# A two-layer decoder on one core: Fourier attention staged by single batch, and the routed block with indirect row transfers

### Which function is being tuned?

```python
# first block: Fourier attention, 16 heads of 32
q, kv = fft(heads(x @ W_q.T)), fft(heads(x @ W_kv.T))
q, kv = q / norm(q), cumsum(kv / norm(kv), axis=rows)
x = layernorm(x + real(ifft(q * kv)) @ W_o.T)
...
# last block: per batch, the 12 best of 100 rows (B*12 = 192 rows, S) go through a transformer layer
scores = h @ w_router
idx = sort(top_k(scores, 12)); sel = h[b, idx]; pos = idx
y = rms_norm(sel, ln1_w)
q, k, v = rope(y @ wq + bq, pos), rope(y @ wk + bk, pos), y @ wv + bv   # 16 heads, 8 kv heads, 128 wide
x1 = sel + softmax(causal(q @ k.T)) @ v @ wo
m = rms_norm(x1, ln2_w)
processed = x1 + (silu(m @ w_gate) * (m @ w_up)) @ w_down               # inner width 2048
g = sigmoid(scores[idx])
x = layernorm(h + h.at[idx].set(g * processed + (1 - g) * sel))
```

### What was edited?

The Fourier stage is unrolled over single batches, and up to five are under way at once. All input goes straight into X by 16 transfers issued at the start. PE turns batch s-2's values, turns input s+1, projects s, sums s-1, projects out s-2, and turns the result of s-3. The masked-attention stage scores each batch's rows as it ends it, and stores the finished rows in `homes`. The routed stage takes its 192 rows, and the rope tables, by indirect transfers. All 16 batches are normalised as if no row were taken, and written out; VectorE does it during the q, k and gated-layer products. Heads go in pairs, one pair's output projection stands between the next pair's products, and the down projection between the gated layer's. Taken rows are normalised by themselves, and overwrite theirs in the output by two indirect transfers.

```diff
 stage_fft_attention, PE:
-            with eng.Fori(0, PAIRS) as it:
-                for par in range(2):
-                    (turn x) ; for par: (project) ; (run_sums) ; (turn val) ; (output) ; (turn new)
+            turn_x(0)
+            for s in range(B + 3):
+                if 0 <= s - 2 < B:
+                    turn_val(s - 2)
+                if s + 1 < B:
+                    turn_x(s + 1)
+                if s < B:
+                    project(s)
+                if 0 <= s - 1 < B:
+                    run_sums(s - 1)
+                if 0 <= s - 2 < B:
+                    output(s - 2)
+                if s >= 3:
+                    turn_new(s - 3)
 stage_masked_attention, VectorE, finish(b):
+                eng.tensor_tensor(prod[:, :], yb, router[:, :], ALU.mult)
+                eng.drain()
+                eng.tensor_reduce(g.score[:, b:b + 1], prod[:, :], AX.X, ALU.add)
 its transfers:
+            def store(b):
+                eng.wait_ge(s_xsaved, b + 1)
+                eng.dma_start(g.homes[b * T:(b + 1) * T, :], X[:, b, :]).then_inc(s_stored, 16)
 stage_routed_block, PE:
-            for c in range(C):
-                for b in range(B):
-                    mm = eng.matmul(PS[:, c // 2, at:at + TAKEN], X[:, b, c * P:(c + 1) * P], pick[:, b, :], ...)
+            for t in range(2):
+                mm = eng.matmul(PS[0:HALF, 5, 2 * t:2 * t + 2], pick[:, 8 * t:8 * t + 8, :]..., places[:, :], ...)
...
+            scores(0)
+            for G in range(KV_HEADS + 1):
+                if G + 1 < KV_HEADS:
+                    scores(G + 1)
+                if G < KV_HEADS:
+                    turn(2 * G)
+                    turn(2 * G + 1)
+                if G >= 1:
+                    project(2 * G - 2)
+                    project(2 * G - 1)
+                if G < KV_HEADS:
+                    values(2 * G)
+                    values(2 * G + 1)
...
-            for b in range(B):
-                eng.matmul(PS[0:T, b % 4, :], pick_T[:, b, :], block_out[:, b // 8, :], ...).then_inc(s_sc, 1)
 VectorE: the scoring of 16 batches goes; in the loop of 12 q and k units:
+                measure(u)
...
+                renew(u)
 and at the end, in place of 16 batches:
+            for t in range(2):
+                eng.scalar_tensor_tensor(mix[:, t, :], PS[0:HALF, 4 + t, :], gate[:, t:t + 1], mix[:, t, :], ALU.mult, ALU.add)
+                ...
+                eng.bn_aggr(stats2[:, t, 6:8], stats2[:, t, 0:6]).then_inc(s_var2, 1)
 GpSimd:
+            for t in range(2):
+                eng.indirect_dma_start(xr[:, t, :], None, g.homes[:, :], bass.IndirectOffsetOnAxis(row_ids[:, t:t + 1], 0)).then_inc(s_xr[t], 16)
+            for t in range(2):
+                eng.indirect_dma_start(cs[:, t, :], None, g.d["cos_sin"][:, :], ...).then_inc(s_cs, 16)
...
+            for t in range(2):
+                eng.indirect_dma_start(g.out..., bass.IndirectOffsetOnAxis(row_ids[:, t:t + 1], 0), mix[:, t, :], None).then_inc(s_wr2, 16)
```

More of the change, by code:

```diff
@@ new lines, in _ @@
+            for n in range(8):
+                m = n % C
+                w_in, s_in = ((wq_in, s_wq), (wkv_in, s_wkv))[n // C]
+                if m == 0:
+                    eng.wait_ge(s_in, 32 if n == 0 else 16)
+                for c in range(C):
+                    mm = eng.matmul(PS[:, n, c * P:(c + 1) * P], w_in[:, m, c * P:(c + 1) * P], dft[:, :], start=True, stop=True)
+                mm.then_inc(s_fold, 1)
+            eng.wait_ge(s_wo, 32)
+            for m in range(C):
+                eng.wait_ge(s_fold_dve if m % 2 else s_fold_act, m // 2 + 1)
+                eng.matmul(PS[:, m, :], idft[:, :], wo_in[:, m, :], start=True, stop=True).then_inc(s_fold, 1)
@@ new lines, in turn_x @@
+            def turn_x(b):
+                eng.wait_ge(s_x[b], 16)
+                if b == 0:
+                    eng.wait_ge(s_id, 16)
+                    eng.wait_ge(s_fold_act, C)
+                    eng.wait_ge(s_fold_dve, C)
+                else:
+                    eng.wait_ge(s_xTc, b)
+                    if b >= 5:
+                        eng.wait_ge(s_xTsaved, b - 4)
+                for c in range(C):
+                    mm = eng.transpose(PS[:, TURN, c * T:(c + 1) * T], X[:, b, c * P:(c + 1) * P], g.ident[0:T, 0:T])
+                mm.then_inc(s_xT, 1)
@@ new lines, in project @@
+            def project(b):
+                par = b % 2
+                eng.wait_ge(s_xTc, b + 1)
+                if b == 0:
+                    eng.wait_ge(s_fold_act, FOLDS // 2)
+                    eng.wait_ge(s_fold_dve, FOLDS // 2)
+                if b >= 2:
+                    eng.wait_ge(s_qn, b - 1)
+                for n, w in ((1, wkv_f), (0, wq_f)):
+                    for c in range(C):
+                        mm = eng.matmul(PS[0:T, 2 * par + n, :], xbT[:, par, c * T:(c + 1) * T], w[:, c, :], start=c == 0, stop=c == C - 1)
+                mm.then_inc(s_qk, 1)
@@ new lines, in run_sums, with turn_val @@
+            def run_sums(b):
+                if b == 0:
+                    eng.wait_ge(s_tri, 16)
+                else:
+                    eng.wait_ge(s_val, b)
+                eng.wait_ge(s_kn, b + 1)
+                eng.matmul(PS[0:T, CUM, :], tri[:, :], kn[:, b % 2, :], start=True, stop=True).then_inc(s_cum, 1)
+            def turn_val(b):
+                eng.wait_ge(s_val, b + 1)
+                if b > 0:
+                    eng.wait_ge(s_vTc, b)
+                for c in range(C):
+                    mm = eng.transpose(PS[:, VT, c * T:(c + 1) * T], val[:, b % 2, c * P:(c + 1) * P], g.ident[0:T, 0:T])
+                mm.then_inc(s_vT, 1)
@@ new lines, in output, with turn_new @@
+            def output(b):
+                eng.wait_ge(s_vTc, b + 1)
+                if b > 0:
+                    eng.wait_ge(s_y, b)
+                for c in range(C):
+                    mm = eng.matmul(PS[0:T, OUT, :], valT[:, b % 2, c * T:(c + 1) * T], wo_f[:, c, :], start=c == 0, stop=c == C - 1)
+                mm.then_inc(s_o, 1)
+            def turn_new(b):
+                eng.wait_ge(s_new, b + 1)
+                eng.wait_ge(s_xTc, min(b + 5, B))
+                if b > 0:
+                    eng.wait_ge(s_xTsaved, b)
+                for c in range(C):
+                    mm = eng.transpose(PS[:, TURN, c * T:(c + 1) * T], X[:, b, c * P:(c + 1) * P], g.ident[0:T, 0:T])
+                mm.then_inc(s_nT, 1)
@@ L195, in _ @@
[L195 to L214, removed]
@@ new lines, in _, with take_x @@
+            for n in range(0, 8, 2):
+                w_f, m = (wq_f, wkv_f)[n // C], n % C
+                eng.wait_ge(s_fold, n + 1)
+                eng.activation(w_f[:, :, m * P:(m + 1) * P], PS[:, n, :].rearrange("p (c n) -> p c n", c=C), ACT.Copy).then_inc(s_fold_act, 1)
+            for m in range(0, C, 2):
+                eng.wait_ge(s_fold, 8 + m + 1)
+                eng.activation(wo_f[:, m, :], PS[:, m, :], ACT.Copy).then_inc(s_fold_act, 1)
+            def take_x(b):
+                eng.wait_ge(s_xT, b + 1)
+                if b >= 2:
+                    eng.wait_ge(s_qk, b - 1)
+                eng.activation(xbT[:, b % 2, :], PS[:, TURN, 0:C * T], ACT.Copy).then_inc(s_xTc, 1)
@@ new lines, in square, with norms, take_val @@
+            def square(b):
+                eng.wait_ge(s_qk, b + 1)
+                if b >= 2:
+                    eng.wait_ge(s_ss, b - 1)
+                eng.activation(sq[:, b % 2, :, :], PS[0:T, 2 * (b % 2):2 * (b % 2) + 2, :], ACT.Square).then_inc(s_sq, 1)
+            def norms(b):
+                eng.wait_ge(s_ss, b + 1)
+                inv_sqrt(eng, ss[:, b % 2, :, :], ss[:, b % 2, :, :]).then_inc(s_rn, 1)
+            def take_val(b):
+                eng.wait_ge(s_vT, b + 1)
+                if b >= 2:
+                    eng.wait_ge(s_o, b - 1)
+                eng.activation(valT[:, b % 2, :], PS[:, VT, 0:C * T], ACT.Copy).then_inc(s_vTc, 1)
@@ new lines, in take_new @@
+            def take_new(b):
+                eng.wait_ge(s_nT, b + 1)
+                eng.activation(XT[:, :, b * T:(b + 1) * T], PS[:, TURN, 0:C * T].rearrange("p (c t) -> p c t", c=C), ACT.Copy).then_inc(s_xTsaved, 1)
+            take_x(0)
+            for s in range(B + 3):
+                if 0 <= s - 2 < B:
+                    take_val(s - 2)
+                if s + 1 < B:
+                    take_x(s + 1)
+                if s < B:
+                    square(s)
+                if s >= 3:
+                    take_new(s - 3)
+                if s < B:
+                    norms(s)
@@ new lines, in _, with sums @@
+            for n in range(1, 8, 2):
+                w_f, m = (wq_f, wkv_f)[n // C], n % C
+                eng.wait_ge(s_fold, n + 1)
+                eng.tensor_copy(w_f[:, :, m * P:(m + 1) * P], PS[:, n, :].rearrange("p (c n) -> p c n", c=C)).then_inc(s_fold_dve, 1)
+            for m in range(1, C, 2):
+                eng.wait_ge(s_fold, 8 + m + 1)
```

(244 more changed lines are left out.)

489 lines of the change are left out of this document (183 added, 306 removed).

### What does the profiler show before the change?

The page is one execution under the profiler, slowest core; times in us unless marked ns, Lnnn a source line. Parts: engine busy times, 40 slices in busy tenths (PEclk is TensorE's granted clock), DMA queues, the critical chain, the costliest instruction groups (busy, mean ns, idle before and its releaser), DMA issues. The chain is left out here.

```text
span 3592.1 us, 58637 instructions
## 1 busy us (share of the span) xinstructions
PE 3127.7 (87%) x25074; PEld 1907.1 (53%) x25074; DVE 1157.3 (32%) x2403; ACT 850.3 (24%) x1655; POOL 473.4 (13%) x717
## 2 busy tenths in 40 slices
PE   6777689999998999999968999999599999938685
PEld 3223345555554467776645676666355555517461
DVE  2333112222223111101124655556314444463314
ACT  2111234444442011111112232222122222201210
POOL 0000000000001501111122222233100000000001
PEclk9777799999999999999987888788699999967696
DMA  1000102111001655555531000000200000030211
GB/s 47 9 9 9 67 24 71 48 48 41 18 15 38 186 170 188 188 188 180 177 85 72 2 2 2 2 2 2 75 17 26 18 26 26 10 154 7 88 47 37
DMA packets 56189, 217.62 MB, mean 61 GB/s; under 512 B 8396, under 2 KB 9717, under 8 KB 43141
## 3 DMA queue, kind: packets, MB, share of 16 engines
q1 hardware_dynamic: 44132, 190.75, 14.7%
q0 software_dynamic: 11808, 23.26, 3.5%
HBM read 170.14 MB, written 43.84 MB: 60 GB/s over the span
## 5 line engine op out<-in xcount | busy, mean ns | idle before, releaser
L818 PE MATMUL PS<-moe_rowsT,moe_wg 128*128 128x256 f32 x800 | 182.6, 381 | 28.1 <-issue 28.1
L1022 DVE TENSOR_TENSOR moe_hid<-PS,moe_sg 128x512 f32<-128x512 f32 x50 | 34.6, 691 | 498.0 <-ACT moe_sg L871 498.0
L505 ACT ACTIVATE ca_E<-PS 128x800 f32<-128x800 f32 (+1 forms) x192 | 159.7, 832 | 131.9 <-PE PS L409 129.9
L396 PE MATMUL PS<-ca_wv,ca_ctx 128*128 128x512 f32 (+1 forms) x384 | 188.5, 615 | 0.1
L818 PEld LDWEIGHTS PS<-moe_rowsT,moe_wg 128*128 128x128 f32 x800 | 150.0, 190 | 62.6 <-issue 44.4
L818 PE MATMUL PS<-moe_rowsT,moe_w 128*128 128x256 f32 x800 | 180.8, 379 | 0.0
L1790 PE MATMUL PS<-ma_wv,ma_ctx 128*128 128x512 f32 (+1 forms) x384 | 176.9, 604 | 0.8 <-DVE ma_V L1900 0.8
L830 PE MATMUL PS<-moe_w,moe_hid 128*128 128x512 f32 x400 | 175.8, 592 | 1.5 <-issue 1.5
L377 PE MATMUL PS<-ca_ctx,ca_wk 128*128 128x361 f32 x512 | 172.0, 479 | 2.4 <-DVE ca_QT L533 2.4
L1780 PE MATMUL PS<-ma_ctx,ma_wk 128*128 128x361 f32 x512 | 164.0, 473 | 0.7 <-ACT ma_QT L1857 0.7
L818 PEld LDWEIGHTS PS<-moe_rowsT,moe_w 128*128 128x128 f32 x800 | 152.0, 190 | 20.7
(11 more groups left out here) (432 smaller groups left out, 5286.2 us busy)
## 6 DMA issues: line engine op xcount, KB each, us to landing
moe_w<-in_moe_W SPq DMA_DIRECT2D x52, 1024.0 KB, 7.1
moe_wg<-in_moe_Wg SPq DMA_DIRECT2D x26, 1024.0 KB, 4.9
slots<-ca_zero SPq DMA_DIRECT2D x10, 1320.0 KB
moe_rows<-slots SPq DMA_DIRECT2D x25, 528.0 KB, 7.9
ca_ctx<-in_ctxT SPq DMA_DIRECT2D x16, 722.0 KB, 5.2
ma_ctx<-in_ctxT SPq DMA_DIRECT2D x16, 722.0 KB, 4.2
rb_w_a<-in_L_ffn_wq SPq DMA_DIRECT2D x1, 4096.0 KB, 15.1
rb_w_c<-in_L_ffn_wo SPq DMA_DIRECT2D x1, 4096.0 KB
```

Source lines behind the costliest of these rows:

```text
L396: mm = eng.matmul(PS[0:n, proj_bank(b, 8 + m), :], ctx[:, b % 2, c, at:at + n], wv[:, c, :], start=c == 0, stop=c == C - 1)
L505: eng.activation(E[0:n, o % 2, u % 3, :, :], PS[0:n, 4:8, 0:2 * T], ACT.Exp, scale=HEAD_X ** -0.5).then_inc(s_e, 1)
L818: mm = eng.matmul(PS[:, k, o * ROWS:(o + 1) * ROWS], w[:, par, c, h * P:(h + 1) * P], rowsT[:, i % 2, c, :], start=c == 0, stop=c == C - 1)
```

### How long did it take before?

| what | us |
|---|---|
| time, median of 3 | 3590.12 (3582.85 to 3592.49) |
| the profiled execution: own time / its span | 3594.24 / 3592.1 |
| Fourier stage: loading and folding weights / the eight pairs | 0 to about 26 / to 377 |
| routed stage, from its first transfer | 3189.6 to 3592.1 |
| - scores of the rows | 3198.2 to 3218.8 |
| - first q product | 3281.4 |
| - heads, first score product to output projection | 3337.1 to 3414.3 |
| - output projection / gated layer / down projection begin | 3414.3 / 3452.3 / 3499.0 |
| busy over the span: PE / VectorE / ScalarE / GpSimd | 3127.7 / 1157.3 / 850.3 / 473.4 |
| mean granted TensorE clock | 0.893 of full speed |

### What was predicted before the run?

It took two stages to wait on chains while PE idles or runs at a lowered clock, with PE the Fourier limit once unrolled. 3590 - 105 (Fourier) - 127 (routed, net) = 3358 us, between 3305 and 3420 with 8 chances in 10.

### Faster or slower?

New time over old: 0.9155, so faster.

The kernel took 3284.73 us (median of 4, 3282.92 to 3285.71) against 3587.39 us before: a ratio of 0.9155, with a 95% interval of 0.9140 to 0.9171. The two profiled executions, with spans of 3592.1 and 3283.9 us, differ by 308.2 us.

| stretch | before, us | after, us | gain | forecast gain |
|---|---|---|---|---|
| Fourier stage, to the next stage's first weight transfer | 376.7 | 236.9 | 139.8 | 105 |
| the four stages between | 2812.9 | 2813.1 | -0.2 | -4 |
| routed stage, to the chosen rows known | 52.8 | 12.5 | 40.3 | 36 |
| from there to the first q product | 39.0 | 23.7 | 15.3 | 21 |
| q, k, v | 55.7 | 54.9 | 0.8 | -3 |

The account below looks back on a forecast made before the run.

Parts of the forecast that it names:

- the 245 us for the Fourier stage: Fourier stage: sixteen batches plus filling and draining take about 245 us instead of 351.
- Fourier stage: PE becomes the limit and its clock rises: Fourier stage, unrolled: PE is the limit and its clock rises, at 13.5 us a batch; gain 105 us.
- Scores moved out, shorter ranking: Routed stage: scores go (20 us, plus most of the wait for constants) and ranking is shorter; about 36 us.
- the scoring in them: Masked attention: scoring and stores cost about 4 us, since PE is the limit there.
- The early norms: Routed stage: VectorE's early norms delay q and k by about 3 us.
- Fetch by indirect transfers: Routed stage, gather up to q: about 18 us instead of 39, gain 21, though competing with 12 MB of weights.
- the slow case of the forecast: Clock does not rise, routed products stay at 0.50, gathers queue behind all weights: near 3700 us; slower given chance 0.02.
- Heads and projection: Routed stage: heads in pairs with the projection between take about 76 us instead of 106, gain 30.
- The tail: Last norms: two tiles of taken rows and the indirect write take about 15 us instead of 62, gain 47.
- the transpose price: Fourier stage: a transpose costs 0.18 us, with 12 of them in a batch.

### Why was the prediction right in direction and too small?

The main cause of the gain is that PE no longer waits in the two rewritten stages: other batches, or other work of the same rows, stand between a product and its consumer. In the Fourier stage, which gave 140 of the 303 us, PE's idle time fell from 91.6 to 13.8 us, and its busy time from 257 to 201 us for the same products, as the granted clock went from 0.78 to 0.98. With the new stage's instructions put one batch after another, that stage ended at 514 us instead of 237, and the kernel took 3561.4 us, 277 more than with the change. That is more than the stage's gain, because the old order by pairs (377 us) had some overlap too. Of the rest, heads and projection gave 49 us in the same way; the tail's 57 us and the 40 us ahead of the fetch are work that was shortened or moved beside other work.

The step of the forecast that failed is the size of its terms, first of all the 245 us for the Fourier stage: the stage itself took 215 us and began 6 us earlier. The heads (76 us forecast, 57.8 measured) and the tail (15 and 8.7) failed the same way.

- **Fourier stage: PE becomes the limit and its clock rises. Right, and undersized**: 105 us gain forecast, 139.8 us measured; this is the largest miss. The term was 13.5 us a batch and, as what is left of 245, about 29 us of filling and draining. A batch took 12.7 us, 13 us less over the sixteen, since a transpose costs 0.09 us there; the 0.18 us came from a stretch of the old kernel at a clock of 0.50, and I had called it a price at full clock. From the first projection product to the end, the stage took 215 us, 16 x 12.7 and 11 more: filling and draining, for which I had no row, were 18 us too high. The earlier start of the projections, 22.05 us instead of 27.96, had no term at all.
- **How much of that is clock.** By the traces, 56 us are PE's shorter busy time, 78 us its shorter idle time, and 6 us the earlier start. With idle gaps of the old stage filled by products that nobody reads, and nothing else changed, its clock went from 0.77 to 1.00 and the stage got 33 us shorter, the kernel taking 3560.4 us; this is net of the filler's own cost, and so a lower bound of the clock's share. The Trainium skill, "TensorE: Matmul & The Clock Gate", section "HAM oscillation — how this bites in real kernels", says that waits between bursts of products can put the array back on its slower clock each time. The old stage's trace agrees: behind waits for the input of 2.2 and 0.8 us, eight instructions took 5.16 us and the next eight, of the same size, 3.60. Early input with the old order gave 25 us (3567.4 us). The two together took 3558.1 us and ended the stage only 1 us earlier than filler alone, as one filler of 3.1 us a pair then stood where no wait was left; so the shares don't add up exactly.
- **Scores moved out, shorter ranking: right**, 40 us against 36. The four stages between, with the scoring in them, took as long as before (2813.1 and 2812.9 us), though I had priced it at 4 us; VectorE's extra 1.8 us a batch did not lengthen them. The early norms, priced at 3 us of the q and k products, cost nothing there either (54.9 us against 55.7). No run tried the scoring and the ranking alone.
- **Fetch by indirect transfers: a little too high a hope**, 15 us against 21. The rows were in use 9.7 us after the issue while all transfer engines were busy with weights (374 GB/s over that stretch, busy share 1.00), and GpSimd then stood 7.5 us. What the slow case of the forecast had feared, a fetch queued behind all 12 MB of weights, did not come: at 374 GB/s they alone take over 30 us. The Trainium skill, "DMA: Bandwidth & Descriptors", section "SWDGE vs HWDGE vs iDMA", says that GpSimd's transfers and those of the sync engine go into different queues of each transfer engine, which takes them in turn; the 9.7 us agree with that, though no run tried it.
- **Heads and projection: right, and undersized**, 49 us against 30, with 4 more in the second norm. The 76 us forecast had no row behind them; a pair with its projection took 6.2 us, eight of them 50, and 8 us are their start and end. With the projection put back behind the heads the kernel took 3299.0 us; heads to gated layer then took 78.4 us instead of 62.7, so the projection between the pairs gave 16 us, and by subtraction from the 115.2 us of before the pairs gave 37.
- **The tail: right, and undersized, 57 us against 47.** It took 8.7 us and not 15, and the old one took 65.4 from the end of the down projection, where I had counted 62. With the whole batches' norms and writes moved back to the end the kernel took 3308.5 us, 24 more, so 24 us were hidden under products. The other 33 are left for a norm of 1.3 us a batch instead of 3.8: VectorE's scaling (0.48 us), its blend (0.75) and its wait for GpSimd's result (1.00) no longer stand in each batch.
- **The range failed** because its lower end of 3305 us allowed 53 us more than the forecast, while nearly all terms, the fetch apart, missed in the same direction. Fourier, heads with norm and the tail together were 67 us too small. Only the transpose price, 13 us, is traced to a cause; the other terms had been set without rows.

### What carries over to other kernels?

When a change fills PE's waits, price its products by rows at the full clock and check the clock of the very stretch a price comes from: here a transpose price read at half clock hid 13 us of the gain. Give filling, draining and the end a row too; set without one, they hid more than that. Where several such terms are cautious in the same way, widen the range on that side. Filling a wait only pays while the wait is there: the same filler gave 33 us in four waits, and cost an estimated 25 us once one of them was gone.

### What did the runs show that I had not expected?

- Work that nobody reads made a stage 33 us shorter: 14 products of 112 columns ahead of each wait raised the granted clock from 0.77 to 1.00. The waits it had lost it over were short, 0.6 to 3.0 us each.
- GpSimd stood 7.46 us between a 0.19 us operation and the next, with a drain between them, after it had issued four indirect transfers; the same two operations later stood 0.14 us apart (3199.57 and 3199.90). That these transfers or their descriptors hold it up is a guess and wasn't tried. Without that gap q might have begun about 5 us sooner (an estimate: the squares of the second half of the rows were ready at 3077.7 us, the factors from them at 3084.1, and that step takes about 1.2 us).
- With heads in pairs and the projection behind them, the clock of the heads was 0.79 instead of 0.53, and they took 45.3 us instead of 77.2. The rows suggest why, though it wasn't tried apart: the chain is gone through 8 times instead of 16, and a VectorE pass over two heads costs less than two passes (0.75 us against 2 x 0.45 for the masked scores).
